# Growth of two combined matrices spread over neighbouring products, and a recut gap and end

## The diff under test

The four pairs of N chunks: from batch 1 on, pair 0 is made in the last output product of the batch before, behind chunk 2, and the others in the first score product at chunks 0, 5 and 8 instead of four pairs at 0, 3, 6, 8. Of M, chunks 0 and 1 are made in the score product of the last step but one, and the other six in the output product behind chunks 1, 2, 4, 6, 7 and 8. ScalarE and VectorE take the pieces at other places in their steps. In the last batch four instead of seven of the eight turned weight blocks are made in the steps, and four behind the last product. In the gap the inverse deviation is computed in three parts, the last for the last tile alone; two scale columns are made earlier; VectorE instead of ScalarE computes the values of tiles 0 and 1. At the end the last tile is scaled by ScalarE, added by VectorE (before: GpSimd) and stored in two column halves.

```diff
-        AMAX_AT = {(0, 5): (0, 1), (0, 7): (2, 3), (1, 5): (4, 5), (1, 7): (6, 7)}
+        AMAX_AT = {(0, 4): (0, 1), (0, 5): (2, 3), (1, 4): (4, 5), (1, 5): (6, 7)}
...
-        PAIRS_AT = (0, 3, 6, 8)
+        FIRST_PAIRS_AT = {0: 0, 3: 1, 6: 2, 8: 3}
+        PAIRS_AT = {0: 1, 5: 2, 8: 3}
+        NEXT_PAIR_AT = 2
+        KEYS_AT_S = {3: 0, 6: 1}
+        KEYS_AT_O = {1: (2,), 2: (3,), 4: (4,), 6: (5,), 7: (6,), 8: (7,)}
...
+            for k, part in enumerate((slice(0, T - TB), slice(T - TB, T - 1), slice(T - 1, T))):
+                pool.wait_ge(var1_ready, k + 1)
+                nc.gpsimd.tensor_tensor(rstd1[:, part], var1[:, part], minus_half[:, part],
+                                        ALU.pow).then_inc(rstd1_ready, 1)
...
                     def between(c):
-                        if n_here and c in PAIRS_AT:
-                            make_n_pair(b, PAIRS_AT.index(c))
+                        if n_here:
+                            m = (FIRST_PAIRS_AT if t == 0 else PAIRS_AT).get(c)
+                            if m is not None:
+                                make_n_pair(b, m)
+                        if m_next and c in KEYS_AT_S:
+                            make_m(KEYS_AT_S[c], uses(b + 1, 0, KEYS_AT_S[c]))
...
-                if last and tt >= 1:
+                if last and 1 <= tt <= 4:
                     turn_w8(tt - 1)
...
                     def next_m(c):
-                        make_m(c - 1, uses(b + 1, 0, c - 1))
+                        for k in KEYS_AT_O.get(c, ()):
+                            make_m(k, uses(b + 1, 0, k))
...
-                    split_product(ps_o, pt_buf[e], n_buf, o_full, ready=n_chunk)
+                    def next_n(c):
+                        if is_step(tt, TB - 1) and c == NEXT_PAIR_AT:
+                            pe.wait_ge(got_v, 32 * b + 64)
+                            make_n_pair(b + 1, 0)
+
+                    split_product(ps_o, pt_buf[e], n_buf, o_full, next_n, n_chunk)
...
-            turn_w8(CT - 1)
+            for a in range(4, CT):
+                turn_w8(a)
...
             for t in range(AHEAD):
                 magnitudes(t, t, t % 2, t < 2)
-                values(t, t, t % 2, t < 2)
+                if t >= 2:
+                    values(t, t, t % 2)
...
+            act.wait_ge(sum_ready, T - 2)
+            for k in range(2):
+                cols = slice((1 - k) * HALF, (2 - k) * HALF)
+                act.wait_ge((y_half, y_full)[k], (1, T)[k])
+                nc.scalar.activation(y_t[1][:, cols], y_ps[1][:, cols], ACT.Copy,
+                                     scale=small[:, 8:9]).then_inc(y_part, 1)
...
+            def first_values(t):
+                dve.wait_ge(got_x1[t], 16)
+                nc.vector.tensor_scalar(v_t[t], x2[t], quant_a[:, t:t + 1], quant_b[:, t:t + 1], ALU.mult,
+                                        ALU.add).then_inc(v_first, 1)
...
+            for k in range(2):
+                cols = slice((1 - k) * HALF, (2 - k) * HALF)
+                dve.wait_ge(y_part, k + 1)
+                nc.vector.tensor_tensor(x2[X2 - 1][:, cols], x2[X2 - 1][:, cols], y_t[1][:, cols],
+                                        ALU.add).then_inc(end_sum, 1)
```

More of the change, by code:

```diff
@@ L261, in xattn_ffn_kernel @@
         v_ready = sem("v_ready")
+        v_first = sem("v_first")
+        y_half = sem("y_half")
+        y_part = sem("y_part")
+        end_sum = sem("end_sum")
         r_ready = sem("r_ready")
@@ L474, in _ @@
                 reload(q, X2 - 1)
-            for i in range(1, X2):
+            for i in range(1, X2 - 1):
                 store_out(T - X2 + i, i)
+            for k in range(2):
+                cols = slice((1 - k) * HALF, (2 - k) * HALF)
+                sp.wait_ge(end_sum, k + 1)
+                sp.dma_start(out_rows[(T - 1) * P:T * P, cols], x2[X2 - 1][:, cols]).then_inc(out_stored[X2 - 1], 16)
             for i in range(X2):
-                sp.wait_ge(out_stored[i], 16 * (T // X2))
+                sp.wait_ge(out_stored[i], 16 * (T // X2) + (16 if i == X2 - 1 else 0))
             sp.wait_ge(kv_stored, 64)
@@ L508, in _, with add_y @@
                 inverse_deviation(2 * j + 1, 1)
[L510 to L516, removed]
+            for k, part in enumerate((slice(0, T - TB), slice(T - TB, T - 1), slice(T - 1, T))):
+                pool.wait_ge(var1_ready, k + 1)
+                nc.gpsimd.tensor_tensor(rstd1[:, part], var1[:, part], minus_half[:, part],
+                                        ALU.pow).then_inc(rstd1_ready, 1)
+            def add_y(t, i):
+                pool.wait_ge(y_ready, t + 1)
+                nc.gpsimd.tensor_tensor(x2[i], x2[i], y_t[i % 2], ALU.add).then_inc(sum_ready, 1)
+            with pool.Fori(0, T // X2 - 1) as q:
                 for i in range(X2):
-                    pool.wait_ge(y_ready, q * X2 + i + 1)
-                    nc.gpsimd.tensor_tensor(x2[i], x2[i], y_t[i % 2], ALU.add).then_inc(sum_ready, 1)
+                    add_y(q * X2 + i, i)
+            for i in range(X2 - 1):
+                add_y(T - X2 + i, i)
         @block.tensor
@@ L634, in step @@
                     m_last = is_step(tt, TB - 1)
+                    m_next = is_step(tt, TB - 2) and not last
                     pe.wait_ge(x_turned, 16 * t + 32)
                     pe.wait_ge(s_read, t + 1)
-                    def between(c):
-                        if n_here and c in PAIRS_AT:
-                            make_n_pair(b, PAIRS_AT.index(c))
+                    if m_next:
+                        pe.wait_ge(got_k, 128 * b + 256)
+                        if b == 2:
+                            pe.wait_ge(w_scale_made, 1)
+                        if b >= 3:
+                            pe.wait_ge(w8_ready, 2 * (b - 2))
+                    def between(c):
+                        if n_here:
[4 more added lines that the diff above has]
+                            make_m(KEYS_AT_S[c], uses(b + 1, 0, KEYS_AT_S[c]))
                     def m_chunk(c):
@@ L733, in linear @@
                                               start=(c == 0), stop=(c == CT - 1))
+                    if k == 0 and is_step(t, T - 1):
+                        mm.then_inc(y_half, 1)
                     if k == 0 and between is not None:
@@ L849, in step @@
                 last = known and t >= T - TB
+                first = known and t == 0
+                here = is_step(tt, 0)
+                piece = QUANT_AT.get((b, tt))
+                grow = is_step(tt, TB - 2) and not last
                 grow_n = lambda c: take_n(c, uses(b, 1, c))
[L851 to L856, removed]
+                grow_m = lambda c: take_m(c, uses(b + 1, 0, c))
+                if first:
+                    act.wait_ge(kv_stored, 64)
+                    grow_n(0)
+                    grow_n(1)
+                if here:
+                    grow_n(2)
+                    grow_n(3)
+                if not first:
                     deviations(t - 1, 1 - e)
-                if is_step(tt, 0):
+                if grow:
+                    grow_m(0)
+                if here:
                     grow_n(4)
-                piece = QUANT_AT.get((b, tt))
                 if piece is not None:
@@ L864, in step @@
                     x_high(t + 2, e)
[L865 to L868, removed]
+                if here:
+                    grow_n(5)
+                    grow_n(6)
+                    grow_n(7)
+                if grow:
+                    grow_m(1)
+                if last and 1 <= tt <= 4:
                     copy_w8(tt - 1)
+                if is_step(tt, TB - 1) and not last:
+                    take_n(0, uses(b + 1, 1, 0))
                 if not known or t + 1 < T:
                     exponentials(t + 1)
-                grow = is_step(tt, TB - 2) and not last
-                grow_m = lambda c: take_m(c, uses(b + 1, 0, c))
+                if is_step(tt, TB - 1) and not last:
+                    take_n(1, uses(b + 1, 1, 1))
                 if grow:
-                    grow_m(0)
-                    grow_m(1)
+                    grow_m(2)
+                    grow_m(3)
                 if not known or t + 1 < T:
@@ L881, in step @@
                 if grow:
-                    for c in range(2, CT):
+                    for c in range(4, CT):
                         grow_m(c)
@@ L904, in _ @@
                 batch(act, b, step, unroll=True)
-            copy_w8(CT - 1)
+            for a in range(4, CT):
+                copy_w8(a)
             def magnitudes(t, i, e, first=False):
@@ L929, in _ @@
             AHEAD = 4
-            act.wait_ge(quant_ready, 1)
+            act.wait_ge(quant_ready, 2)
             for t in range(AHEAD):
                 magnitudes(t, t, t % 2, t < 2)
-                values(t, t, t % 2, t < 2)
+                if t >= 2:
+                    values(t, t, t % 2)
+            act.wait_ge(quant_ready, 3)
             def step2(t, i, first=False):
@@ L948, in _ @@
```

(60 more changed lines are left out.)

## The program it belongs to

```python
x = x + xattn(layernorm(x), ctx, Wq, Wkv, Wout)   # x: 8 x 1024 x 1024 f32; ctx: 8 x 64 x 256; 16 heads of 64
x = x + ffn(layernorm(x), Wffn)                   # Wffn: 1024 x 1024 bf16

def xattn(q, latent, Wq, Wkv, Wout):
    k, v = split(latent @ Wkv.T, 2)               # 64 keys a batch
    scores = einsum('bhqd,bhkd->bhqk', heads(q @ Wq.T), heads(k)) / 8
    attn = softmax(where(causal, scores, min))
    return merge(einsum('bhqk,bhkd->bhqd', attn, heads(v))) @ Wout.T

def ffn(x, w):                                    # one scale for all of x, one for all of w
    w8, w_scale = quant_e4m3(w)
    x8, x_scale = quant_e4m3(x)                   # scale = max(amax / 448, 1e-12)
    return bf16((x8 @ w8.T) * (x_scale * w_scale))
```

## Where the time went without the edit

| what | value |
|---|---|
| time of the profiled execution | 1823.34 us |
| its span on the core | 1821.5 us |
| TensorE matmul busy | 1747.5 us (96%) |
| VectorE busy | 1341.1 us (74%) |
| ScalarE busy | 691.2 us (38%) |
| TensorE busy from 225 to 1500 us (1275 us) | 1257.60 us |
| TensorE busy from 1554 to 1570 us, and granted clock | 8.07 us, 0.56 |
| TensorE busy from 1590 to 1800 us (210 us) | 210.00 us |
| one high part of N on ScalarE, one low part on VectorE | 1020 ns, 1219 ns |

### Profiler output for the unedited kernel

The page is one execution under the profiler, slowest core; times in us unless marked ns, Lnnn a source line. Parts: engine busy times, 40 slices in busy tenths (PEclk is TensorE's granted clock), DMA queues, the critical chain, the costliest instruction groups (busy, mean ns, idle before and its releaser), DMA issues.

```text
span 1821.5 us, 26733 instructions
## 1 busy us (share of the span) xinstructions
PE 1747.5 (96%) x10730; PEld 840.7 (46%) x10730; DVE 1341.1 (74%) x1839; ACT 691.2 (38%) x644; POOL 187.2 (10%) x143
## 2 busy tenths in 40 slices
PE   7689999999999999999999999999999999799998
PEld 4434454445444544454445444544454444355554
DVE  6776678667866777777777777777777664777775
ACT  6632233223322332233223322332233221688886
POOL 0000000000000000000000000000000020355555
PEclk9899999999999999999999999999999999899999
DMA  9665535553545344545453545454544443677763
GB/s 316 157 180 132 127 96 115 135 135 94 116 130 142 93 116 127 133 105 113 130 134 104 119 124 133 105 119 125 134 104 107 127 114 116 256 274 266 267 239 138
DMA packets 371545, 263.96 MB, mean 145 GB/s; under 512 B 322304, under 2 KB 324864, under 8 KB 370944
## 3 DMA queue, kind: packets, MB, share of 16 engines
q1 hardware_dynamic: 371456, 262.71, 52.7%
HBM read 119.28 MB, written 71.30 MB: 105 GB/s over the span
## 4 chain that ended last, share of the span: by engine, by line
issue 89%; POOL 9%; PE 1%; DVE 0%; POOLq 0%; ACT 0%; DMA 0%; DVEq 0%
POOL m_buf L519 4%; POOL tile_space L519 3%; POOL rstd_x L502 1%; PE ps_all L559 1%; POOL rstd L512 1%; DVE amax L992 0%; DMA tile_space<-in_ctx_dram 0%; POOLq L506 0%; POOL amax_all L497 0%; DVE tile_space L986 0%; ACT tile_space L757 0%; PE ps_all L539 0%; POOLq L518 0%; ACT wo_t L762 0%; PE ps_all L549 0%
## 5 line engine op out<-in xcount | busy, mean ns | idle before, releaser
L607 PE MATMUL ps_all<-m_buf,tile_space 128*128 128x512 f16 x3072 | 679.3, 380 | 4.7 <-DVE wo_t L1200 4.7
L607 PE MATMUL ps_all<-n_buf,tile_space 128*128 128x512 f16 x3024 | 671.1, 379 | 0.0
L607 PEld LDWEIGHTS ps_all<-m_buf,tile_space 128*128 128x128 f16 x3072 | 298.8, 98 | 372.2 <-issue 14.2
L607 PEld LDWEIGHTS ps_all<-n_buf,tile_space 128*128 128x128 f16 x3024 | 291.6, 98 | 345.1 <-issue 3.3
L732 PE MATMUL ps_all<-wo_t,tile_space 128*128 128x512 bf16 x1024 | 233.4, 381 | 0.8 <-DVE tile_space L1303 0.8
L828 ACT ACTIVATE tile_space<-tile_space,neg_mean 128x1024 f32<-128x1024 f32 x63 | 72.4, 1149 | 293.0 <-DVE neg_mean L1100 293.0
L824 ACT ACTIVATE tile_space<-tile_space,score_scale 128x1024 f32<-128x1024 f32 x64 | 73.5, 1148 | 281.2 <-DVE tile_space L1070 281.2
L502 POOL TENSOR_TENSOR rstd_x<-veps_x,minus_half 128x1 f32<-128x1 f32 x64 | 35.3, 551 | 1406.5 <-DVE veps_x L1043 1406.5
L732 PEld LDWEIGHTS ps_all<-wo_t,tile_space 128*128 128x128 bf16 x1024 | 98.0, 98 | 107.8 <-issue 1.9
L1074 DVE TENSOR_REDUCE hsum<-tile_space 128x16 f32<-128x1024 f32 x64 | 78.1, 1220 | 77.8 <-ACT tile_space L824 77.8
L820 ACT ACTIVATE tile_space<-tile_space 128x1024 f16<-128x1024 f32 x64 | 67.6, 1057 | 175.6 <-DVE tile_space L1080 175.6
(11 more groups left out here) (125 smaller groups left out, 1694.3 us busy)
## 6 DMA issues: line engine op xcount, KB each, us to landing
tile_space<-in_x_dram SPq DMA_DIRECT2D x128, 512.0 KB, 3.8
x_scratch<-tile_space SPq DMA_DIRECT2D x64, 512.0 KB, 2.9
m_buf<-x_scratch SPq DMA_DIRECT2D x32, 512.0 KB, 4.0
tile_space<-x_scratch SPq DMA_DIRECT2D x32, 512.0 KB, 4.0
out_dram<-m_buf SPq DMA_DIRECT2D x32, 512.0 KB, 2.9
out_dram<-tile_space SPq DMA_DIRECT2D x32, 512.0 KB, 2.9
m_buf<-in_L_xattn_Wq_dram SPq DMA_DIRECT2D x4, 1024.0 KB, 11.2
n_buf<-in_L_xattn_Wout_dram SPq DMA_DIRECT2D x2, 2048.0 KB, 18.5
```

What stands on the lines that cost most here:

```text
L607: mm = nc.tensor.matmul(to[:, cols], left[:, ls, c * P:(c + 1) * P], right[:, rs, c, cols], start=(c == 0 and i == 0), stop=(c == CT - 1 a ...
```

## Forecast, written ahead of the run

TensorE, busy 96% of the span, was taken as the bound. Growth 16.5, turns 1.8, gap 1.1, 1.2 and 0.2, and end 2 us sum to 22.8 us; allowing 2 us for new waits gave 1801 us, range 1796 to 1810 us.

## Timing with the edit

New time over old: 0.9877, so faster.

The changed kernel took 1799.57 us, the median of four runs (1799.28 to 1799.89), against 1821.92 us before, measured beside it. The ratio is 0.9877, with a 95% interval from 0.9861 to 0.9892: 22.35 us, or 1.2%, faster. The profiled execution took 1799.89 us.

A forecast was written before the change was run, and what follows sets the result against it.

The forecast's parts named there:

- Growth: At batch boundaries: most of TensorE's waits for N (16.6 us) and M (5.8 us) go, about 16.5 us gained.
- The terms of that sum: Growth waits: 22.4 - 2 (ahead of first batch) - 1.6 (first batch) - 2.1 (later boundaries), about 16.5 us.
- Three weight turns leave the busy steps: Last batch: three turns of 0.61 us each move from busy steps to the idle gap, 1.8 us gained.
- Gap: Before the second stage: one-column power gains 1.1 us, values leaving the first tile's chain 1.2, reordered columns 0.2.
- End: Last tile: passes and store become halves, only the second counting, VectorE in GpSimd's place; about 2 us gained.
- Allowance of 2 us for new waits: Whole kernel: 2 us set against the summed gain of 22.8 us for waits the change might add.
- The rival way: Seven boundaries: growth passes ahead of the next softmax stall TensorE, 34 us; kernel ends at 1850 us; chance of slower 0.02.

## Review

### Why the prediction was right, and where it missed

The forecast was 1801 us with a range from 1796 to 1810 us; measured were 1799.57 us. The main cause stands as forecast: **TensorE hardly waits any longer at the batch boundaries until ScalarE and VectorE have emptied the two PSUM buffers in which the combined matrices grow.** With the growth alone moved into the kernel before, it took 1805.39 us against 1822.34 us, 16.95 of the 22.35 us.

- *Growth, forecast 16.5 us.* Right in size: 16.95 us alone. The forecast left 0.3 us of wait at each later boundary; the trace shows 0.34 us. What decides is whether a buffer is free by the time its pair is due, and that hangs on the order of work of both engines that clear it: VectorE gets to it only after the mean, variance, peak and normalising of a tile, and ScalarE takes the second chunk of a pair only after the high part of that tile. With pairs at chunks 0, 3 and 6 in place of 0, 5 and 8 and all else as changed, TensorE waited 2.7 us a boundary and the kernel took 1822.3 us, the time before. So it wasn't enough to move one pair out of the product; the spacing had to fit the order of these two engines.
- *The terms of that sum.* That 16.5 us came out is partly luck, as two errors cancelled. The forecast counted 1.6 us of waits for N in the first batch, which stay; the trace before shows 3.1 us there. From the second batch on the waits came to 13.6 us for N and 3.4 us for M, which less 0.3 us at seven boundaries is only 14.9 us. On the other side the waits for M are too small: the trace gives 1.02 us at each of seven boundaries, 7.1 us, and putting M back cost 6.55 us. The waits count from a modelled end of the matmul before.
- *Not in the forecast: the weight maxima.* Two of four pairs of VectorE passes over the weight stood right before the growth at the first two boundaries. At each of them the kernel before had two more waits for N, of 0.93 and 0.16 us. With the maxima in an earlier step those boundaries gained 1.2 us more than the others; with the maxima alone put back, the wait for N there was 1.40 us in place of 0.34 us, 2.1 us in all.
- *Three weight turns leave the busy steps, forecast 1.8 us.* This step failed. Put back, the kernel took 1799.44 us, the same. The forecast took each turn at its busy time, 0.61 us, and as if TensorE had no slack there. But a turn takes 0.45 us from start to start, and the last output product waits 3.5 us for its turned probabilities anyway, so that the turns of the last two steps cost nothing. That leaves 0.45 us for the third, which the measured times don't show; in the trace the last product ran 0.65 us longer without the turns, for a reason that stays open.
- *Gap, forecast 2.5 us.* Right by the traces: 2.56 us. The one-column power saved 1.08 us, the rest of the chain to the first magnitudes about 0.3 us, VectorE's values 1.17 us.
- *End, forecast about 2 us.* Right by the traces: 2.01 us.
- *Allowance of 2 us for new waits.* No new wait showed at the boundaries. What took time was the first batch, 1.4 us longer at a lower clock, for a reason that stays open.

That the total came within 1.5 us is partly luck as well: the 1.8 us of the turns didn't come, about 2.1 us from the maxima were not in the sum, and of the 2 us allowed for new waits 1.4 us went, on the first batch and not on waits.

The rival way, growth passes ahead of the softmax that make TensorE wait there, didn't happen: from 225 to 1480 us TensorE waited for nothing but N, 2.4 us in all.

### What to carry to other kernels

Where an engine that limits the kernel fills buffers that two others must empty, add up the passes from the filling to the freed buffer, in each emptying engine's own order and with the other work that stands between them, and leave that much work of the limiting engine ahead of the next filling. Here those passes took 4.14 us against three chunks of 4.06 us; two chunks too early took back 22 us, about 6.5 us of it by a lower clock. Put work that isn't urgent, as the weight maxima, away from the steps in which an emptying engine is already late. Before work is moved out of a busy step, check whether the next thing there waits for something else anyway, and take the gain of a wait from the starts of the products on both sides of it as well as from the waits.

### What the runs showed of the hardware

- A wait can cost more than its length. With pairs three chunks apart TensorE waited 2.7 us at each of seven boundaries. Behind three of these waits the granted clock stayed 1.00, and the pair took 1.49 us; behind four it was 0.66 over the next 5 us, part of that at the lower of the two levels of 1.2 and 2.4 GHz, and the pair took 2.1 to 2.7 us. A batch was 1.6 us longer for it. In the kernel before, TensorE waited 1.63 us ahead of its last pair at each of six boundaries read, and each time the pair behind it took 1.49 us at most. The Trainium skill, "TensorE: Matmul & The Clock Gate", Part 1, says that the gate follows how busy the array has been of late, and that where the change falls varies from run to run. The trace fits this: the same wait met both levels within one execution.
- The first batch ran at different clocks. In the changed kernel the first score product took 13.35 us, at a granted clock of 0.66 (79 to 88 us). With M, the turns or the maxima put back it took 12.94 to 13.28 us at 0.65 to 0.69; in the kernel before, with the growth alone and with the pairs three chunks apart it took 12.12 to 12.21 us at 0.81 to 0.82. The kernel with the pairs three chunks apart has the code of the changed kernel up to that point, so the code alone doesn't decide it. Whether the change makes the lower clock likelier was not tried.
- VectorE's add of the first column half at the end took 1.29 us, that of the second 0.69 us. The first ran while GpSimd's add of the tile before was still going on (1791.41 to 1793.53 us), the second after it. The Trainium skill, "SBUF — State Buffer", section "SBUF: two separate sides", says that VectorE with two SBUF inputs and GpSimd take one shared port pair for a whole instruction, and the other waits. The two durations agree with that; the second half set the end, so it cost nothing here.
